# A cross-attention and FFN kernel: the setup's scans spread over later slots, the last eight tiles' low parts by VectorE

## The chip, the cores and the metric

One core of one Trainium2 chip runs the whole kernel. The metric is the device time of one execution in microseconds; lower is better. Engines are named as in the profile: PE is TensorE, DVE is VectorE, ACT is ScalarE, POOL is GpSimd, SP issues the DMAs.

## What is computed

The reference, cut to what matters (32 batches of 128 tokens, C = 512, context width 128, 16 query heads and 4 key/value heads of 32, inner width I = 2048):

```python
def reference(x, ctx, q_norm_w, k_norm_w, w_out, gate_w, up_w, down_w):
    x = x + xattn(_layernorm(x), ctx, ctx, q_norm_w, k_norm_w, w_out)
    return x + ffn(_layernorm(x), gate_w, up_w, down_w)

def xattn(q, k, v, q_norm_w, k_norm_w, w_out):
    q, k = rope(rms_norm(q, q_norm_w)), rope(rms_norm(k, k_norm_w))
    attn = softmax(where(causal, q @ k.T / sqrt(32), -1e30))   # grouped heads
    return (attn @ v) @ w_out.T

def _mx_dequant(t):                      # blocks of 32 along the last dim
    scales = maximum(max_abs(blocks) / 448, 1e-30)
    return (blocks / scales).astype(float8_e4m3fn).astype(float32) * scales

def ffn(x, gate_w, up_w, down_w):
    h = silu(_mx_dequant(x) @ _mx_dequant(gate_w).T) * (_mx_dequant(x) @ _mx_dequant(up_w).T)
    return _mx_dequant(h) @ _mx_dequant(down_w).T
```

## The kernel before

Every fp32 product is made as three fp16 matmuls, high by high, high by low and low by high (function `three`, L624 to L628). So each weight is kept in SBUF as two fp16 halves: `gate_t`, `up_t`, `down_t`, `wo_t`, first index 0 the high part and 1 the low part. The program has a setup, which quantizes and transposes the weights, and then a pipeline of 128 steps (`drive`) of attention and FFN; attention runs 16 steps ahead of FFN (`LEAD`), and 23 such leading steps are laid between the setup's slots (`early_steps`).

**The setup in slots.** There are 52 slots: gate 0 to 15, `w_out` 16 to 19, up 20 to 35, down 36 to 51, one 128x512 tile each. The engines work on a tile at different times, each in its own written order (one loop over i in each engine's block). For tile t: POOL multiplies the raw tile by the blocks' inverse scales (L909, two slots ahead), ACT takes the scaled absolute value into one of two banks (L793, one slot ahead), DVE in slot t adds and subtracts it (L1220, L1230), which rounds to fp8, POOL multiplies by the scales (L921), PE makes four 128x128 transposes into one of three banks, `bk_gate`, `bk_up`, `bk_pt` (L659), ACT copies them out as the high part (L799), PE subtracts the high part in the bank by a matmul with minus identity (L637), and ACT copies the rest out as the low part (L785). For `w_out` DVE makes the low part itself, from the bank and the high part (L1226), and no PE subtraction is needed.

**The scans.** Before its tiles can be scaled, a matrix is read whole into the space of its own result (`scan`), and DVE takes the maxima of its blocks, four reduces of 128x2048 (`look_at`, L1116), then the matrix's peak and the inverses (L1128, L1122, L1123). Gate is scanned before slot 0. `setup_item(i)` puts the rest ahead of the slot's own work: the context's maximum (L1169) and that of `w_out` (L1173) in slots 2 and 3, up in slots 5 to 8 with the inverses in 9, down in 10 to 13 with the inverses in 14. Three exchanges bring maxima of all partitions together (`EXCHANGE`): PE transposes the peaks (L643, slot `SEEN_AT`), DVE takes the top (`tops`, L1136 to L1139, slot `TOP_AT`), PE transposes it back (L646), and DVE derives factors and scales the matrix's block scales (`make_scalings`, L1147 to L1163, slot `SCALE_AT`). The first is gate's, the second that of context, `w_out` and up together, the third down's.

**The end of the setup.** The loops of PE, ACT and DVE run four slots longer than there are tiles. PE then waits for all low parts (`w_lo`, `w_lo_wo`) before the first step of `drive`, whose first work is gate matmuls into `bk_gate`; DVE waits for the same and then releases SP's `drive` (`setup_done`).

**The loads.** SP issues the norm weights and rope angles first, then gate in four parts, constants, the ring's second and third load (four raw tiles each, 1 MB), the context, `w_out`, up whole and, once the context's maximum is taken, down whole.

Of the kernel before, what the change touches and what calls it, by code (L numbers as in the profile page):

```python
# [22 lines left out]
P = 128  # L23
# [21 lines left out]
EARLY = 23  # L45
GROUP = 8


def bass_xattn_ffn(nc, x, ctx_in, q_norm_w, k_norm_w, w_out, gate_w, up_w, down_w,
# [23 lines left out]
    with ExitStack() as stack:  # L73
# [6 lines left out]
        def sem(name):  # L80
            return stack.enter_context(nc.semaphore(name))
# [153 lines left out]
        w_lo_wo = sem("w_lo_wo")  # L235
# [134 lines left out]

        def wait_lo(eng, t):
# [45 lines left out]
        def _(sp):  # L417
# [98 lines left out]

            sp.dma_start(norm_b[:, 0:NH, :].rearrange("p h d -> p (h d)"),
# [5 lines left out]
            for q in range(4):  # L523
                sp.dma_start(scan[0][:, 2048 * q:2048 * q + 2048].rearrange(rows_of, k=512),
                             gate_w.rearrange(row_major, p=P)[:, 4 * q:4 * q + 4, :]).then_inc(gate_in[q], 16)
            for dst, src in ((mask, causal), (ident, eye32), (ident16, eye16)):
# [28 lines left out]
        def _(pe):  # L555
            def step(b, c):
# [74 lines left out]
            for i in range(SLOTS + 4):  # L631
                t = i - 4
                if t >= 0 and not is_wo(t):
                    if t == 0:
                        pe.wait_ge(minus_ready, 1)
                    pe.wait_ge(w_hi, t + 1)
                    pe.matmul(t_banks[t % 3][:].rearrange("p (k r) -> p k r", k=4), minus16[:], weight_slot(t)[0](0),  # L637
                              start=False, stop=True, skip_group_check=True).then_inc(w_rest, 1)
                t = i - 2
                for n, (c0, c1) in enumerate(EXCHANGE):  # L640
                    if i == SEEN_AT[n]:
                        pe.wait_ge(su_peak, n + 1)
                        pe.transpose(bk_row[0:c1 - c0, 0:P], peak[:, c0:c1], ident[:]).then_inc(su_turned, 1)  # L643
                    if i == TOP_AT[n]:
                        pe.wait_ge(su_top, n + 1)
                        pe.transpose(bk_row[:, 256:256 + c1 - c0], spread_top[0:c1 - c0, :],  # L646
                                     ident[0:c1 - c0, 0:c1 - c0]).then_inc(su_gmax, 1)
                if 0 <= t < SLOTS:
                    if is_wo(t):
                        if t == WO_AT:  # L650
                            pe.wait_ge(wo_in, 16)
                        src = wo_raw[:, (t - WO_AT) * C:(t - WO_AT + 1) * C]
                    else:
                        pe.wait_ge(w_d, rounded(t) + 1)
                        src = wd[rounded(t) % 2]
                    if t >= 3:
                        wait_lo(pe, t - 3)
                    for n in range(4):
                        last = pe.matmul(t_banks[t % 3][:, n * P:(n + 1) * P], src[:, n * P:(n + 1) * P], ident[:],  # L659
                                         start=n == 0, stop=n == 3, is_transpose=True)  # L660
# [10 lines left out]
        def _(act):  # L671
# [107 lines left out]
            for i in range(-1, SLOTS + 4):  # L779
# [3 lines left out]
                if t >= 0 and not is_wo(t):  # L783
                    act.wait_ge(w_rest, rounded(t) + 1)
                    nc.scalar.activation(weight_slot(t)[0](1), t_banks[t % 3][:].rearrange("p (k r) -> p k r", k=4),  # L785
                                         ACT.Copy).then_inc(w_lo, 1)
# [8 lines left out]
                if 0 <= t < SLOTS:  # L795
                    act.wait_ge(w_t, t + 1)
                    src = t_banks[t % 3][:].rearrange("p (k r) -> p k r", k=4)
# [131 lines left out]
        def _(v):  # L929
# [213 lines left out]
            def make_scalings(n):  # L1143
# [5 lines left out]
                link(v.tensor_scalar(wblk[n][:, 0, :], wblk[n][:, 0, :], col(inv2, (PG, PU, PD)[n]), -2.0 ** 14,  # L1149
                                     ALU.mult, ALU.mult))  # L1150
                v.sem_inc(w_scale, 1)
# [5 lines left out]
                if n == 2:  # L1157
# [7 lines left out]
            def setup_item(i):  # L1165
# [16 lines left out]
                for n in (1, 2):  # L1182
# [5 lines left out]
            v.wait_ge(norm_in, 32)  # L1188
            link(v.tensor_reduce(col(peak, PQ), norm_b[:, 0:NH, :].rearrange("p h d -> p (h d)"), AX, ALU.max,
                                 apply_absolute_value=True))  # L1190
            link(v.tensor_reduce(col(peak, PK), norm_b[:, NH:NQK, :].rearrange("p h d -> p (h d)"), AX,
                                 ALU.max, apply_absolute_value=True))
            powers(PQ, PK + 1)

            link(v.tensor_scalar(FQ, col(inv2, PQ), -2.0 ** 9, None, ALU.mult))
            link(v.tensor_scalar(FK, col(inv2, PK), 2.0 ** 10, None, ALU.mult))
            link(v.tensor_scalar(FS, col(pow2, PQ), col(pow2, PK), 2.0 ** -19 * float(HD) ** -0.5,
                                 ALU.mult, ALU.mult))
            v.sem_inc(tab_fac, 1)
            for q in range(4):  # L1200
                v.wait_ge(gate_in[q], 16)
# [10 lines left out]
            for i in range(SLOTS + 4):  # L1212
# [9 lines left out]
                if t >= 0 and is_wo(t):  # L1222
                    v.wait_ge(w_hi, t + 1)
                    src = t_banks[t % 3][:].rearrange("p (k r) -> p k r", k=4)
                    dst, scale = weight_slot(t)
                    v.scalar_tensor_tensor(dst(1), src, scale, dst(0), ALU.mult, ALU.subtract  # L1226
                                           ).then_inc(w_lo_wo, 1)
# [4 lines left out]
            v.wait_ge(w_lo, 3 * TILES)  # L1232
            v.wait_ge(w_lo_wo, KT)
# [40 lines left out]
```

## Time and profile before

| | |
|---|---|
| device time, median of 3 runs | 1369.55 us (1368.49 to 1370.4) |
| the profiled execution's own time | 1368.93 us |
| its span, first to last instruction | 1367.1 us |
| busy, share of the span | PE 90%, DVE 81%, POOL 76%, ACT 56%, weight loads 44% |
| first gate matmul of `drive` | 217.37 us |
| mean granted PE clock | 0.963 |

Times are from the start of the span. Busy is the time in which an engine had an instruction running; a line like `[0.79 <-DMA x]` behind an instruction says that the engine was idle for so long before it, and what ended that. The chain that ended last is 68% PE over the span, and 6% of it is issue time.

### The profile page before, as it was taken

What the parts mean: (1) busy time and instruction counts of PE and PEld (TensorE: products, weight loads), DVE (VectorE), ACT (ScalarE), POOL (GpSimd) and SP (SyncE); (2) the same over time, 40 slices, a digit from 0 to 9 for tenths busy, and PEclk for the clock granted to TensorE, in tenths of its full rate; (3) what the DMA queues carried; (4) which work ended last, traced back from release to release, by engine and by line L of the source; (5) the groups of instructions that cost most, each with busy time, mean ns of one, the idle gap of its engine ahead of it and who ended that gap; (6) DMA issues with size and microseconds to landing.
All of it is one profiled execution on the core that took longest, in us unless ns stands there. A gap on an engine that the chain in (4) does not pass through costs nothing.

```text
span 1367.1 us, 26049 instructions
## 1 busy us (share of the span) xinstructions
PE 1228.1 (90%) x7302; PEld 603.8 (44%) x7302; DVE 1110.2 (81%) x2190; ACT 761.2 (56%) x1593; POOL 1037.7 (76%) x966
## 2 busy tenths in 40 slices
PE   0345558999999999999999999999999999999997
PEld 0123334444444444444444444444444444444442
DVE  7998775888888888888888888888888888876553
ACT  1458875556656555555565555665655556553221
POOL 3659995888888888888888888888788878765552
PEclk9995667999999999999999999999999999999999
DMA  9816753666566656565566665566665576663222
GB/s 315 303 56 143 175 116 76 122 130 133 124 133 133 129 127 135 129 134 129 127 127 128 132 128 128 129 136 136 129 134 127 125 123 136 128 123 82 62 55 54
DMA packets 467286, 177.40 MB, mean 130 GB/s; under 512 B 431904, under 2 KB 436384, under 8 KB 466208
## 3 DMA queue, kind: packets, MB, share of 16 engines
q1 hardware_dynamic: 467232, 176.77, 58.0%
q8 instruction: 23, 0.38, 0.1%
q14 instruction: 31, 0.25, 0.1%
HBM read 55.05 MB, written 16.78 MB: 53 GB/s over the span
## 4 chain that ended last, share of the span: by engine, by line
PE 68%; POOL 9%; DVE 7%; issue 6%; ACT 4%; DMA 2%; SPq 2%; POOLq 0%; DVEq 0%; ACTq 0%
PE bk_gate L626 7%; PE bk_gate L627 7%; PE bk_gate L628 7%; PE bk_acc L626 7%; PE bk_up L628 7%; PE bk_up L627 7%; PE bk_up L626 7%; PE bk_acc L627 7%; PE bk_acc L628 7%; PE bk_row L626 2%; PE bk_row L627 2%; PE bk_row L628 2%; PE bk_s L600 2%; POOL area L821 2%; DVE area L1116 1%
## 5 line engine op out<-in xcount | busy, mean ns | idle before, releaser
L686 ACT ACTIVATE bk_ht<-area 128x512 f32<-128x512 f32 x128 | 77.0, 602 | 290.2 <-POOL area L836 290.2
L826 POOL TENSOR_TENSOR area<-area 128x512 f16<-128x512 f32 x128 | 148.2, 1158 | 102.1 <-ACT area L715 102.1
L821 POOL TENSOR_TENSOR area<-area 128x512 f32<-128x512 f32 x128 | 135.5, 1059 | 109.2 <-DVE area L977 109.1
L626 PE MATMUL bk_acc<-down_t,area 128*128 128x512 f16 x512 | 195.1, 381 | 6.3 <-DMA area<-area 6.2
L626 PE MATMUL bk_gate<-gate_t,area 128*128 128x512 f16 x512 | 194.8, 380 | 1.8 <-DVE area L995 0.7
L628 PE MATMUL bk_acc<-down_t,area 128*128 128x512 f16 x512 | 195.1, 381 | 0.0
L627 PE MATMUL bk_acc<-down_t,area 128*128 128x512 f16 x512 | 195.1, 381 | 0.0
L627 PE MATMUL bk_gate<-gate_t,area 128*128 128x512 f16 x512 | 194.6, 380 | 0.0
L628 PE MATMUL bk_gate<-gate_t,area 128*128 128x512 f16 x512 | 194.6, 380 | 0.0
L627 PE MATMUL bk_up<-up_t,area 128*128 128x512 f16 x512 | 194.0, 379 | 0.0
L626 PE MATMUL bk_up<-up_t,area 128*128 128x512 f16 x512 | 194.0, 379 | 0.0
L628 PE MATMUL bk_up<-up_t,area 128*128 128x512 f16 x512 | 194.0, 379 | 0.0
L830 POOL TENSOR_TENSOR area<-area 128x512 f16<-128x512 f32 x128 | 168.6, 1317 | 13.3 <-ACT area L709 13.3
L696 ACT ACTIVATE area<-area 128x128 f32<-128x128 f32 x512 | 162.6, 389 | 28.6 <-DVE area L947 28.4
L836 POOL TENSOR_TENSOR area<-area 128x512 f32<-128x512 f32 x128 | 142.2, 1111 | 20.2 <-DVE area L1025 20.2
L715 ACT ACTIVATE area<-area 128x512 f16<-128x512 f32 x128 | 80.5, 629 | 133.0 <-POOL area L821 131.2
L975 DVE SCALAR_TENSOR_TENSOR area<-bk_ht,area 128x512 f32<-128x512 f32 x128 | 87.6, 684 | 71.2 <-ACT bk_ht L686 71.2
L1002 DVE SCALAR_TENSOR_TENSOR area<-bk_up,area 128x512 f32<-128x512 f32 x128 | 88.5, 691 | 32.6 <-PE bk_up L628 18.6
L995 DVE SCALAR_TENSOR_TENSOR area<-area,bk_gate 128x512 f32<-128x512 f32 x128 | 86.9, 679 | 27.4 <-ACT area L703 27.3
L941 DVE SCALAR_TENSOR_TENSOR area<-bk_s,fac,mask 128x512 f32<-128x512 f32 x128 | 93.5, 731 | 10.4 <-ACT down_t L785 6.9
L703 ACT ACTIVATE area<-bk_gate,fac 128x512 f32<-128x512 f32 x128 | 85.6, 669 | 24.3 <-PE bk_gate L628 24.2
L709 ACT ACTIVATE area<-area 128x512 f16<-128x512 f32 x128 | 80.1, 626 | 30.9 <-DMA area<-area 28.3
(180 smaller groups left out, 2765.9 us busy)
## 6 DMA issues: line engine op xcount, KB each, us to landing
area<-in_x_dram SPq DMA_DIRECT2D x64, 256.0 KB, 2.8
area<-area SPq DMA_TRANSPOSE x576, 3.1
x_scratch<-area SPq DMA_DIRECT2D x32, 256.0 KB, 2.2
area<-x_scratch SPq DMA_DIRECT2D x32, 256.0 KB, 3.0
out_dram<-area SPq DMA_DIRECT2D x32, 256.0 KB, 2.2
gate_t<-in_L_ffn_gate_w_dram SPq DMA_DIRECT2D x4, 1024.0 KB, 10.3
up_t<-in_L_ffn_up_w_dram SPq DMA_DIRECT2D x1, 4096.0 KB, 17.4
down_t<-in_L_ffn_down_w_dram SPq DMA_DIRECT2D x1, 4096.0 KB, 18.9
```

The costliest lines, as they stand in the source:

```text
L626: pe.matmul(dst, lhs_hi, rhs_hi, start=start, stop=False)
L627: pe.matmul(dst, lhs_hi, rhs_lo, start=False, stop=False)
L628: return pe.matmul(dst, lhs_lo, rhs_hi, start=False, stop=stop)
L696: last = nc.scalar.activation(sm[kc % 2][:, n, :], sm[kc % 2][:, n, :], ACT.Exp, bias=nmax[kc % 2][:, n:n + 1])
L821: nc.gpsimd.tensor_tensor(blocks(hd), blocks(yq[(c - 1) % 2]), spread(hm[(c - 1) % 2], NB), ALU.mult).then_inc(hd_ready, 1)
L826: nc.gpsimd.tensor_tensor(hdp[:, 1, :], hd, hdp[:, 0, :], ALU.subtract).then_inc(hlo_ready, 1)
L830: nc.gpsimd.tensor_tensor(pp[:, 1, :], sm[kc % 2].rearrange("p h t -> p (h t)"), pp[:, 0, :], ALU.subtract).then_inc(pl_ready, 1)
L836: nc.gpsimd.tensor_tensor(blocks(yq[c % 2]), blocks(hh32), spread(hinv[c % 2], NB), ALU.mult).then_inc(y_ready, 1)
L941: v.scalar_tensor_tensor(sm[kc % 2], bk_s[:].rearrange("p (h t) -> p h t", t=P), FS, mask[:].unsqueeze(1).broadcast_to([P, NR, P]), ALU.mu ...
L975: v.scalar_tensor_tensor(y, bk_ht[:], SNAP_FLOOR, y, ALU.max, ALU.add).then_inc(z_ready, 1)
L995: v.scalar_tensor_tensor(th, th, 1.0, bk_gate[:], ALU.add, ALU.mult).then_inc(ga_ready, 1)
L1002: v.scalar_tensor_tensor(hh32, bk_up[:], H_SCALE, th, ALU.mult, ALU.mult).then_inc(h_ready, 1)
```

## The change

It has five parts. Gate's first quarter is loaded and scanned ahead of the norm weights and their scales, and the context load is issued ahead of the ring's third load. The scan of up goes to slots 8, 10, 12 and 14 with the inverses in 15, that of down to 21, 23, 25 and 27 with the inverses in 28. Context and `w_out` get an exchange of their own (4, 6, 8), up's stands in 16, 18, 20 and down's in 29, 31, 33. The low parts of the last eight tiles (44 to 51) are made by DVE, as for `w_out` (no longer by PE and ACT), and the last tile goes to the bank `bk_acc`. Before `drive` PE waits only for the low parts of tiles 48 and 49; it waits for the last one in step 2, ahead of the down matmuls.

```diff
+LAST = 8
...
-        SEEN_AT = (0, 9, 14)
-        TOP_AT = (0, 11, 16)
-        SCALE_AT = (0, 13, 18)
-        EXCHANGE = ((PG, PG + 1), (PC, PU + 1), (PD, PD + 1))
+        SEEN_AT = (0, 4, 16, 29)
+        TOP_AT = (0, 6, 18, 31)
+        SCALE_AT = (0, 8, 20, 33)
+        SCAN_AT = (0, 8, 21)
+        EXCHANGE = ((PG, PG + 1), (PC, PO + 1), (PU, PU + 1), (PD, PD + 1))
...
+        def by_vector(t):
+            return is_wo(t) or t >= SLOTS - LAST
...
         def wait_lo(eng, t):
-            if is_wo(t):
-                eng.wait_ge(w_lo_wo, t - WO_AT + 1)
-            else:
-                eng.wait_ge(w_lo, rounded(t) + 1)
+            eng.wait_ge(w_lo_v if by_vector(t) else w_lo, lo_count(t))
+
+        def t_bank(t):
+            return bk_acc if t == SLOTS - 1 else t_banks[t % 3]
...
+            load_gate(0)
             sp.dma_start(norm_b[:, 0:NH, :].rearrange("p h d -> p (h d)"),
...
-            for q in range(4):
-                sp.dma_start(scan[0][:, 2048 * q:2048 * q + 2048].rearrange(rows_of, k=512),
+            for q in range(1, 4):
+                load_gate(q)
...
             early_steps(0, step)
-            load_ring(2)
             sp.dma_start(ctx_all.rearrange("p (b c) -> p b c", c=CK),
                          ctx_in.rearrange("b t c -> t b c")).then_inc(ctx_all_in, 16)
+            load_ring(2)
...
+                if not live and b + c == 2:
+                    wait_lo(pe, SLOTS - 1)
...
-            for i in range(SLOTS + 4):
+            for i in range(SLOTS + 2):
                 t = i - 4
-                if t >= 0 and not is_wo(t):
+                if t >= 0 and not by_vector(t):
...
-                    if t >= 3:
+                    if 3 <= t < SLOTS - 1:
                         wait_lo(pe, t - 3)
...
+                if i == SCALE_AT[3] + 1:
+                    pe.wait_ge(w_scale, 3)
...
-            pe.wait_ge(w_lo, 3 * TILES)
-            pe.wait_ge(w_lo_wo, KT)
+            for t in range(SLOTS - 4, SLOTS - 2):
+                wait_lo(pe, t)
...
-                if t >= 0 and not is_wo(t):
+                if t >= 0 and not by_vector(t):
                     act.wait_ge(w_rest, rounded(t) + 1)
...
-                for w, first in ((1, SEEN_AT[1] - 4), (2, SEEN_AT[2] - 4)):
-                    if first <= i < first + 4:
-                        if i == first:
+                for w in (1, 2):
+                    q, odd = divmod(i - SCAN_AT[w], 2)
+                    if odd == 0 and 0 <= q < 4:
+                        if q == 0:
                             v.wait_ge((up_in, down_in)[w - 1], 16)
-                        look_at(w, i - first)
-                    if i == first + 4:
+                        look_at(w, q)
+                    if i == SCAN_AT[w] + 7:
                         matrix_peak(w)
                         inverses(w, slice(0, TILES * NB))
...
             for q in range(4):
+                if q == 1:
+                    norm_scales()
                 v.wait_ge(gate_in[q], 16)
                 look_at(0, q)
...
                 t = i - 4
-                if t >= 0 and is_wo(t):
+                if t >= 0 and by_vector(t):
                     v.wait_ge(w_hi, t + 1)
...
-            v.wait_ge(w_lo, 3 * TILES)
-            v.wait_ge(w_lo_wo, KT)
+            v.wait_ge(w_lo, 3 * TILES - LAST)
+            v.wait_ge(w_lo_v, KT + LAST)
             v.sem_inc(setup_done, 1)
```

How this moves instructions, at three places. Line numbers are each program's own: L1138 is after what L1116 is before, L1251 and L1261 are L1220 and L1230. First DVE, slots 6 to 8: `area<-up_t` is a reduce of up's scan, `area<-bk_acc,area` and `area<-bk_ht,area` the two halves of a tile's rounding. Before:

```order
L1116 TENSOR_REDUCE area<-up_t 128x64
L1220 SCALAR_TENSOR_TENSOR area<-bk_acc,area 128x512
L1230 SCALAR_TENSOR_TENSOR area<-bk_acc,area 128x512
L1116 TENSOR_REDUCE area<-up_t 128x64
L1220 SCALAR_TENSOR_TENSOR area<-bk_ht,area 128x512
L1230 SCALAR_TENSOR_TENSOR area<-bk_ht,area 128x512
L1116 TENSOR_REDUCE area<-up_t 128x64
L1220 SCALAR_TENSOR_TENSOR area<-bk_acc,area 128x512
L1230 SCALAR_TENSOR_TENSOR area<-bk_acc,area 128x512
```

After, the same slots, with the second exchange's steps on DVE (`top<-bk_row`, `pow<-bk_row`):

```order
L1158 TENSOR_REDUCE top<-bk_row 2x1
L1159 TENSOR_SCALAR top<-top 2x1
L1161 TENSOR_SCALAR area<-top 2x128
L1251 SCALAR_TENSOR_TENSOR area<-bk_acc,area 128x512
L1261 SCALAR_TENSOR_TENSOR area<-bk_acc,area 128x512
L1251 SCALAR_TENSOR_TENSOR area<-bk_ht,area 128x512
L1261 SCALAR_TENSOR_TENSOR area<-bk_ht,area 128x512
L1138 TENSOR_REDUCE area<-up_t 128x64
L1169 COPY pow<-bk_row 128x2
L1170 RECIPROCAL inv<-pow 128x2
L1177 TENSOR_SCALAR fac<-inv 128x1
L1178 TENSOR_SCALAR fac<-inv 128x1
```

Three reduces stood here ahead of three tiles; one is left, and the small instructions of an exchange have come.

Second DVE again, slots 22 and 23 after the change, where `wo_t<-...` is the low part of a tile of `w_out` and `bk_s` holds attention scores:

```order
L1251 SCALAR_TENSOR_TENSOR area<-bk_acc,area 128x512
L1257 SCALAR_TENSOR_TENSOR wo_t<-bk_gate,fac,wo_t 128x4x128
L1261 SCALAR_TENSOR_TENSOR area<-bk_acc,area 128x512
L1138 TENSOR_REDUCE area<-down_t 128x64
L1251 SCALAR_TENSOR_TENSOR area<-bk_ht,area 128x512
L1257 SCALAR_TENSOR_TENSOR wo_t<-bk_up,fac,wo_t 128x4x128
L1261 SCALAR_TENSOR_TENSOR area<-bk_ht,area 128x512
L963 SCALAR_TENSOR_TENSOR area<-bk_s,fac,mask 128x512
```

The reduce of down, which stood between the scans of slots 10 to 13, is now among the leading steps' work.

Third PE, from the last leading step in the setup (`bk_s`) to the first gate matmul; `minus` is the subtraction of a high part, `ident,area` the transposes. Before:

```order
L600 MATMUL bk_s<-area 128x128 x4
L637 MATMUL bk_up<-down_t,minus 128x512
L659 MATMUL bk_gate<-ident,area 128x128 x4
L637 MATMUL bk_pt<-down_t,minus 128x512
L659 MATMUL bk_up<-ident,area 128x128 x4
L637 MATMUL bk_gate<-down_t,minus 128x512
L659 MATMUL bk_pt<-ident,area 128x128 x4
L637 MATMUL bk_up<-down_t,minus 128x512
L659 MATMUL bk_gate<-ident,area 128x128 x4
L637 MATMUL bk_pt<-down_t,minus 128x512
L637 MATMUL bk_gate<-down_t,minus 128x512
L626 MATMUL bk_gate<-gate_t,area 128x512
```

After:

```order
L618 MATMUL bk_s<-area 128x128 x4
L679 MATMUL bk_gate<-ident,area 128x128 x4
L679 MATMUL bk_up<-ident,area 128x128 x4
L679 MATMUL bk_pt<-ident,area 128x128 x4
L679 MATMUL bk_acc<-ident,area 128x128 x4
L646 MATMUL bk_gate<-gate_t,area 128x512
```

Six subtractions are gone, and tile 51's transposes stand directly ahead of the gate matmuls.

## Rows read from the trace of the kernel before

**Rows 1.** three stretches: length, busy (PE, PEld, DVE, ACT, POOL), PE clock, DMA, GB/s

```profile
28.30:98.90 70.60, 27.54 (x104) 17.73 (x104) 65.56 (x88) 31.87 (x59) 42.54 (x40) 1.00 0.55 200
98.90:145.30 46.40, 23.16 (x151) 15.38 (x151) 37.85 (x73) 39.19 (x88) 42.90 (x43) 0.56 0.62 140
145.30:210.70 65.40, 34.64 (x221) 21.81 (x221) 49.38 (x99) 51.94 (x111) 60.95 (x58) 0.66 0.58 137
```

**Rows 2.** waits, 0 to 100 us (who, for whom, total us, times, longest)

```profile
POOL area L921 <- DVE area L1230: 36.6, 12, 11.1
```

**Rows 3.** DVE by time, start (start us, us, instruction, idle before, ender)

```profile
6.73 0.69 DVE L1189 TENSOR_REDUCE peak<-area 128x1 f32<-128x512 f32 x1 [5.62 <-DMA area<-in_L_xattn_k_norm_w_dram]
...
8.78 1.46 DVE L1101 TENSOR_SCALAR pow<-pow 128x2 f32<-128x2 f32 x1
```

**Rows 4.** the SP queue by time, the four gate loads

```profile
2.61 2.51 SPq L524 DMA_DIRECT2D gate_t<-in_L_ffn_gate_w_dram  x4
```

**Rows 5.** the page, part 2: GB/s in each of 40 slices of the span

```profile
GB/s 315 303 56 143 175 116 76 122 130 133 124 133 133 129 127 135 129 134 129 127 127 128 132 128 128 129 136 136 129 134 127 125 123 136 128 123 82 62 55 54
```

**Rows 6.** POOL by time at the start, the second rope table

```profile
8.68 1.54 POOL L889 TENSOR_TENSOR rope_s<-area,sin_sb 128x640 f32<-128x640 f32 x1
```

**Rows 7.** DVE by line from 28.3 to 98.9 us, the scan of down

```profile
L1116 DVE TENSOR_REDUCE area<-down_t 128x64 f32<-128x2048 f32 x4 | 9.1, 2275 | 0.0
```

**Rows 8.** DVE by time, exchanges, inverses and slot 20

```profile
71.26 0.28 DVE L1136 TENSOR_REDUCE top<-bk_row 3x1 f32<-3x128 f32 x1
...
72.12 0.69 DVE L1220 SCALAR_TENSOR_TENSOR area<-bk_ht,area 128x512 f32<-128x512 f32 x1 [0.16 <-DVE area L1139]
...
81.67 0.16 DVE L1147 COPY pow<-bk_row 128x3 f32<-128x3 f32 x1
...
83.33 0.69 DVE L1220 SCALAR_TENSOR_TENSOR area<-bk_ht,area 128x512 f32<-128x512 f32 x1 [0.15 <-DVE fac L1155]
...
84.66 0.41 DVE L1128 TENSOR_REDUCE peak<-area 128x1 f32<-128x256 f32 x1
...
87.95 0.69 DVE L1220 SCALAR_TENSOR_TENSOR area<-bk_acc,area 128x512 f32<-128x512 f32 x1
...
90.61 0.27 DVE L1136 TENSOR_REDUCE top<-bk_row 1x1 f32<-1x128 f32 x1
...
94.81 1.20 DVE L982 SCALAR_TENSOR_TENSOR area<-area,fac 128x128 f16<-128x128 f32 x1
...
98.90 0.68 DVE L1220 SCALAR_TENSOR_TENSOR area<-bk_acc,area 128x512 f32<-128x512 f32 x1
```

**Rows 9.** DVE by time, the reduce of the context

```profile
31.87 4.42 DVE L1169 TENSOR_REDUCE peak<-down_t 128x1 f32<-128x4096 f32 x1 [0.79 <-DMA down_t<-in_ctx_dram]
```

**Rows 10.** POOL by time, a rescaling, the setup's last

```profile
210.77 1.05 POOL L921 TENSOR_TENSOR area<-area 128x512 f32<-128x512 f32 x1 [0.28 <-DVE area L1230]
```

**Rows 11.** DVE's waits from 98.9 to 145.3 us

```profile
DVE area L1220 <- ACT bk_acc L793: 2.9, 1, 2.9
DVE area L961 <- ACT area L691: 2.0, 1, 2.0
DVE area L1009 <- PE bk_qo L628: 1.2, 2, 1.0
DVE area L1220 <- ACT bk_ht L793: 1.1, 2, 0.7
```

**Rows 12.** PE by time, last transposes and first gate matmul

```profile
212.90 1.06 PE L659 MATMUL bk_gate<-ident,area 128*128 128x128 f32 x4
...
217.37 0.61 PE L626 MATMUL bk_gate<-gate_t,area 128*128 128x512 f16 x1 [0.69 <-ACT down_t L785]
```

**Rows 13.** DVE by time, the last slots of the setup

```profile
206.77 0.69 DVE L1048 TENSOR_REDUCE bk_row<-area 128x16 f32<-128x512 f32 x1 [2.30 <-ACT area L739]
...
210.00 0.69 DVE L1230 SCALAR_TENSOR_TENSOR area<-bk_ht,area 128x512 f32<-128x512 f32 x1
```

**Rows 14.** DVE by line from 98.9 to 145.3 us, one low part

```profile
L1226 DVE SCALAR_TENSOR_TENSOR wo_t<-bk_up,fac,wo_t 128x512 f16<-128x512 f32 x2 | 1.5, 740 | 0.0
```

More of the change, by code:

```diff
@@ L369, in rounded, with lo_count @@
             return min(t, WO_AT) + max(0, t - WO_AT - KT)
+        def by_vector(t):
+            return is_wo(t) or t >= SLOTS - LAST
+        def lo_count(t):
+            if by_vector(t):
+                return t - WO_AT + 1 if is_wo(t) else t - (SLOTS - LAST) + KT + 1
+            return rounded(t) + 1
         def wait_lo(eng, t):
-            if is_wo(t):
-                eng.wait_ge(w_lo_wo, t - WO_AT + 1)
-            else:
-                eng.wait_ge(w_lo, rounded(t) + 1)
+            eng.wait_ge(w_lo_v if by_vector(t) else w_lo, lo_count(t))
+        def t_bank(t):
+            return bk_acc if t == SLOTS - 1 else t_banks[t % 3]
         def slot(m):
@@ L515, in load_ring, with load_gate @@
                 sp.dma_start(ring[q % 2], src).then_inc(ring_in[q % 2], 16)
+            def load_gate(q):
+                sp.dma_start(scan[0][:, 2048 * q:2048 * q + 2048].rearrange(rows_of, k=512),
+                             gate_w.rearrange(row_major, p=P)[:, 4 * q:4 * q + 4, :]).then_inc(gate_in[q], 16)
+            load_gate(0)
             sp.dma_start(norm_b[:, 0:NH, :].rearrange("p h d -> p (h d)"),
@@ L636, in _ @@
                     pe.wait_ge(w_hi, t + 1)
-                    pe.matmul(t_banks[t % 3][:].rearrange("p (k r) -> p k r", k=4), minus16[:], weight_slot(t)[0](0),
+                    pe.matmul(t_bank(t)[:].rearrange("p (k r) -> p k r", k=4), minus16[:], weight_slot(t)[0](0),
                               start=False, stop=True, skip_group_check=True).then_inc(w_rest, 1)
@@ L655, in _ @@
                         src = wd[rounded(t) % 2]
[L656 removed]
+                    if 3 <= t < SLOTS - 1:
                         wait_lo(pe, t - 3)
                     for n in range(4):
[L659 removed]
+                        last = pe.matmul(t_bank(t)[:, n * P:(n + 1) * P], src[:, n * P:(n + 1) * P], ident[:],
                                          start=n == 0, stop=n == 3, is_transpose=True)
                     last.then_inc(w_t, 1)
+                if i == SCALE_AT[3] + 1:
+                    pe.wait_ge(w_scale, 3)
                 early_steps(i, step)
[L664 to L665 removed]
+            for t in range(SLOTS - 4, SLOTS - 2):
+                wait_lo(pe, t)
             drive(pe, step)
@@ L777, in _ @@
             last.then_inc(tab_done, 1)
-            for i in range(-1, SLOTS + 4):
+            for i in range(-1, SLOTS + 3):
                 if i == SCALE_AT[1] + 1:
@@ L1148, in make_scalings @@
                 link(v.reciprocal(inv2[:, c0:c1], pow2[:, c0:c1]))
-                link(v.tensor_scalar(wblk[n][:, 0, :], wblk[n][:, 0, :], col(inv2, (PG, PU, PD)[n]), -2.0 ** 14,
-                                     ALU.mult, ALU.mult))
-                v.sem_inc(w_scale, 1)
+                if n != 1:
+                    w = (0, 0, 1, 2)[n]
+                    link(v.tensor_scalar(wblk[w][:, 0, :], wblk[w][:, 0, :], col(inv2, c0), -2.0 ** 14,
+                                         ALU.mult, ALU.mult))
+                    v.sem_inc(w_scale, 1)
                 if n == 1:
@@ L1186, in setup_item, with norm_scales @@
                         make_scalings(n)
[L1188 to L1199, printed above, removed]
+            def norm_scales():
+                v.wait_ge(norm_in, 32)
+                link(v.tensor_reduce(col(peak, PQ), norm_b[:, 0:NH, :].rearrange("p h d -> p (h d)"), AX, ALU.max,
+                                     apply_absolute_value=True))
+                link(v.tensor_reduce(col(peak, PK), norm_b[:, NH:NQK, :].rearrange("p h d -> p (h d)"), AX,
+                                     ALU.max, apply_absolute_value=True))
+                powers(PQ, PK + 1)
+                link(v.tensor_scalar(FQ, col(inv2, PQ), -2.0 ** 9, None, ALU.mult))
+                link(v.tensor_scalar(FK, col(inv2, PK), 2.0 ** 10, None, ALU.mult))
+                link(v.tensor_scalar(FS, col(pow2, PQ), col(pow2, PK), 2.0 ** -19 * float(HD) ** -0.5,
+                                     ALU.mult, ALU.mult))
+                v.sem_inc(tab_fac, 1)
             for q in range(4):
+                if q == 1:
+                    norm_scales()
                 v.wait_ge(gate_in[q], 16)
```

16 lines of the change are left out of this document (8 added, 8 removed).

## The prediction

> **What bounds the kernel now.** I read the page first: after about 217 us PE is busy without a gap to the end, at the higher clock level. The setup ahead of it is 16% of the span, and the change touches nothing else, so a microsecond taken from the setup should be one taken from the whole. Then the stretches by engine. From 28.3 us, where slot 0 begins, to 98.9 us, slot 20, DVE is busy 65.6 of 70.6 us and POOL 42.5, ACT 31.9 [rows 1]. What looks like the engines' common pace is DVE alone: POOL's rescaling (L921) waits 36.6 us for DVE's L1230 up to 100 us [rows 2]. From slot 20 to slot 34 (98.9 to 145.3) POOL is busy 42.9 of 46.4 us and DVE 37.9; from slot 34 to slot 51's end POOL is busy 61.0 of 65.4 and DVE 49.4 [rows 1]. So the reader should see DVE's bound first, then POOL's, while DVE has 5.0, 8.5 and 16.0 us to spare in the three stretches, issue time included.
>
> **The change part by part.** Five places, in order of time; I call the slots by i, a tile's last quantizing half (L1230) its q, and its low part lo.
>
> *Start.* Gate's first quarter is loaded ahead of the norm weights, and DVE scans it before the norm scales. Now DVE is idle until 6.73 us, when the k norm weights land [rows 3]. The gate loads are issued from 2.61 us [rows 4], and the first will now go 1.9 us sooner; but it is 1 MB, and the small norm loads go behind it. What DVE does is the same, so only the landing counts. As it now starts on the larger load, I take 0.4 us sooner, between 1.4 later and 0.4 sooner: in the first slice of the page the queues moved 315 GB/s [rows 5], so 1 MB is 3.3 us, and 6.73 + 3.3 - 1.9 = 8.1. One more thing may change: a tiny tensor_scalar took 1.46 us at 8.78 and ended at 10.24 [rows 3], with POOL's product, which ran from 8.68 to 10.22 [rows 6]. After the edit POOL's first four tile products can start right after the first quarter's inverses, so they stand beside the same small instructions, and I book no gain; bound 2.1 us (two such instructions). Term: **-0.4**, from -2.5 to +1.4.
>
> The Trainium skill's page SBUF — State Buffer (Who interferes with whom) says that a DVE tensor_scalar in a two-port mode and a GpSimd instruction take one port pair as an exclusive lock, while a tensor_reduce on this chip never does; by that rule the tiny instruction waited for the product to end, and the trace agrees. It speaks against moving inverses and scalings to where POOL is busier: eight tensor_scalars at half a product (0.5 us) each, times 0.92 instead of 0.60 busy, are an estimated 1.3 us, and the total would be 1365.5 and not 1364.2.
>
> *Slots 0 to 19.* What leaves DVE: the scan of down, four reduces of 2.28 [rows 7], with issue 9.2; its peak and inverses, from 84.66 to 87.95, 3.3; the third exchange of maxima with its scalings, from 90.61 to 94.81, 4.2 [rows 8]. The context load is issued ahead of the second ring load (1 MB), so DVE's 0.8 us wait for it [rows 9] goes. Together 17.5. The scan of up only moves within the stretch (slots 5 to 8 become 8, 10, 12, 14). What comes: context and w_out get an exchange of their own, 0.9 (as from 71.26 to 72.12), and of the scaling (1.7, from 81.67 to 83.33 [rows 8]) only the copy and reciprocal are done twice, 0.4. Slot 20's quantizing would so begin at 98.9 - 17.5 + 1.3 = 82.7, if DVE never waited.
>
> Two waits come. Slots 4, 5 and 7 are left with 1.4 us of DVE work each, while POOL needs two products of 1.05 a slot [rows 10]; most of it is covered by what POOL and ACT do during the 4.4 us context reduce, and I add 0.5 (between 0 and 2.1). And after slot 15's q, L1060 of the early step needs POOL's two rope products (as [rows 6], 1.54 each) behind the rescaling, with issue 4.2 in all, beside which DVE has only the exchange's 0.9 and L982's 1.2: 2.1 us. Slot 20 at 85.3: **-13.6**, from -16.2 to -9.9. The low end has no wait; the high one has 2.1 and the whole 4.2.
>
> *Slots 20 to 33.* Here stand now the scan of down (slots 21, 23, 25, 27), its inverses (28) and the exchange (31, 33): 9.2 + 3.3 + 4.2 = 16.7 us more on DVE. The stretch took 46.4, of which DVE waited 7.2: 2.9 + 1.1 for ACT's abs, 2.0 for ACT's L691, 1.2 for PE's bk_qo [rows 11]. If the added work fills all of it, the stretch takes 46.4 - 7.2 + 16.7 = 55.9; if none, 63.1. POOL (42.9 busy) and ACT (39.2) fit in either. The 1.2 for bk_qo comes right after the slot's own work and stays; the ACT waits come from bursts of step work in single slots, and a reduce of 2.3 in every second slot lets ACT run ahead. I leave 2.0 in all: 57.9, **+11.5**, from +9.5 to +16.7. Behind PE's new wait in slot 31 (L646, now in line for DVE's spread maximum) stand slot 31's transposes and what an early step has on PE; they feed tile 29, whose high part is wanted two slots later, so they have cover; without it, one transpose, 1.1 [rows 12].
>
> The other moves cost nothing. POOL needs up's inverses at tile 20 and down's at tile 36, both made three or more slots earlier. The ring tile loaded behind the context is tile 8's, later by the context's 2 MB, 6.7 us at 315 GB/s; the context landed at 31.9 [rows 9], the ring tile follows at once, and POOL reaches tile 8 in slot 6, behind DVE's reduces of 4.4 and 2.3 and four slots of 1.4, 12 us. If that cover goes, POOL waits up to 6.7.
>
> *Slots 34 to 51.* POOL's work is unchanged and it is 93% busy [rows 1]: **0**. POOL's 4.4 us of idle are the bound; a third of it, -1.5, may go as POOL enters with no backlog.
>
> *The end.* On the clock of before, the last q ends at 210.69 [rows 13], POOL rescales at 210.77 (1.05) [rows 10], PE, ACT, PE and ACT make transposes, high part and low part tile after tile, and the first gate matmul starts at 217.37, released by the last low part L785 [rows 12]. After the change DVE makes the low parts of tiles 44 to 51, 0.74 each as its sister L1226 [rows 14], between the two quantizing halves; PE's subtraction and ACT's copy go, 8 each. Four of the eight stand in slots 48 to 51 ahead of the last q; one of these falls into DVE's wait of 2.30 ahead of L1048 [rows 13], so q ends 3 x 0.74 = 2.2 later, at 212.9. POOL 0.1 + 1.05, then transposes of tile 51 in a bank of its own, 0.1 + 1.06: the gate matmuls start at 215.2. **-2.2**, from -4.4 (the lows cost the q nothing) to -0.2. The last two low parts then lie beside matmuls of 0.61 that are needed anyway. If their cover went, they would cost 1.5.
>
> **Sum.** -0.4 - 13.6 + 11.5 + 0 - 2.2 = **-4.7 us**. The profiled execution took 1368.93 us, 1.8 more than its span, and 0.6 less than the median of the runs shown: 1364.2.
>
> **The rivals.**
> *All slack is used* (0.22): no added wait in slots 0 to 19 and none left in slots 20 to 33, and POOL's third of the idle. -0.4 - 16.2 + 9.5 - 1.5 - 2.2 = -10.8: 1358.1. For it: DVE's waits are for engines under 85% busy. Against: they are bursts, and the buffers are two tiles deep.
> *The slack stays where it is* (0.13): +16.7 in the second stretch, total +0.5: 1369.4. For it: a reduce stands ahead of its slot's quantizing, so it delays what ACT and POOL get. Against: in slots 5 to 8, with such reduces, DVE waited for nothing after the first.
> *The gate matmuls wait all the same* (0.05), the change not doing what it says: tile 51's transposes or bank hold PE until high and low part are done, 2 x 0.74: 1365.7.
> *Slower, by the low parts on DVE* (0.07): PE's transposes of tile t wait for the low part of tile t-3, which on DVE stands in slot t+1 behind its first half, the step's scores and the high part of ACT. If DVE waits for ACT as long as the low part takes, each of eight tiles costs 1.48 in the loop DVE, POOL, PE: 11.8 in place of 2.2, total +4.9: 1373.8. From 1.2 us a tile on, this makes the kernel slower. Against it: in the last slots ACT's high part comes right behind its abs, while DVE is at the first half.
>
> **How the numbers follow.** The forecast has 0.53. A measurement of this kernel can tell about 0.2%, 2.7 us. Faster by more than that: forecast (all but its upper edge, 0.50), all slack used, gate matmuls waiting: 0.77. Within: the slack that stays and the edge, 0.16. Slower: 0.07. The range takes the forecast, the gate case, the staying slack at 1369.4 and most of the used slack: 1357.0 to 1369.5; what it leaves out is the slower rival and the lower part of the faster one.
>
> **What would show it.** In the profile after: slot 20's quantizing near 85 us; four reduces of down_t between about 88 and 112; slot 34's near 143; DVE's waits in that stretch down from 7 to about 2 us; POOL over 90% busy from there on; the first gate matmul at 212.7, released by PE's own order or by DVE and not by ACT. If slot 20 comes earlier but the last q not, the slack stayed. If slot 34 is early and the gate matmuls are not, the eight low parts are at fault. It would be wrong altogether if PE showed new gaps after the setup.

## The result and the profile after

| | before | after |
|---|---|---|
| device time, median of 6 runs each | 1369.12 us (1368.49 to 1370.4) | 1356.91 us (1355.1 to 1358.99) |
| the profiled execution: time, span | 1368.93, 1367.1 | 1357.95, 1356.2 |
| first quantizing half of slot 0 | 28.34 | 26.78 |
| of slot 20 | 98.90 | 83.36 |
| of slot 34 | 145.30 | 136.60 |
| end of the last q | 210.69 | 203.85 |
| first gate matmul | 217.37 | 205.94 |
| from there to the span's end | 1149.73 | 1150.26 |

The ratio is 0.9908, 95% interval 0.9896 to 0.992: 12.2 us faster, where 4.7 was forecast. The time lies 0.1 us under the range, and next to the rival "all slack is used" (1358.1). One execution of e10, 1911.08 us at a granted clock of 0.66, is slow beside all others, and the medians here are without it.

The windows view of after, for the stretches of [rows 1] on its own clock (length, busy of PE, PEld, DVE, ACT and POOL with instructions, PE clock, DMA share, GB/s):

```profile
26.80:83.40 56.60, 29.59 (x104) 17.28 (x104) 51.73 (x75) 32.45 (x62) 42.06 (x40) 1.00 0.75 264
83.40:136.60 53.20, 23.57 (x153) 15.95 (x153) 50.55 (x89) 38.65 (x85) 43.13 (x42) 0.55 0.54 119
136.60:203.90 67.30, 33.05 (x220) 21.46 (x221) 51.21 (x104) 50.19 (x108) 61.49 (x59) 0.65 0.60 133
```

DVE's idle time in the middle stretch is 2.65 us, against 8.55 before [rows 1]; POOL's busy time is the same. DVE's three longest entries there, from the waits view (total us, times, longest), to be set against [rows 11]:

```profile
DVE area L1094 <- DVE area L1089: 0.3, 2, 0.2
DVE area L1031 <- PE bk_qo L648: 0.2, 1, 0.2
DVE area L1144 <- DVE peak L1150: 0.2, 1, 0.2
```

The others are DVE's own links. Of another engine DVE waits 0.2 us, for PE: 7.0 of the 7.2 us of waits have gone, where 5.2 were forecast. DVE by time at the places that the prediction names (start, us, instruction, idle before and its ender): the start, slot 7, L1082 behind POOL's rope products, slot 20, down's inverses and exchange, slot 34:

```profile
5.98 2.29 DVE L1138 TENSOR_REDUCE area<-gate_t 128x64 f32<-128x2048 f32 x1 [4.87 <-DMA gate_t<-in_L_ffn_gate_w_dram]
...
10.52 0.49 DVE L1121 TENSOR_SCALAR pow<-peak 128x2 uint32<-128x2 uint32 x1
11.04 1.46 DVE L1123 TENSOR_SCALAR pow<-pow 128x2 f32<-128x2 f32 x1
...
46.77 0.69 DVE L1251 SCALAR_TENSOR_TENSOR area<-bk_ht,area 128x512 f32<-128x512 f32 x1 [0.42 <-ACT bk_ht L815]
...
79.55 1.59 DVE L1082 TENSOR_TENSOR area<-area 128x640 f32<-128x640 f32 x1 [1.49 <-POOL area L874]
...
83.36 0.69 DVE L1251 SCALAR_TENSOR_TENSOR area<-bk_acc,area 128x512 f32<-128x512 f32 x1
...
112.21 0.46 DVE L1004 SCALAR_TENSOR_TENSOR area<-area,fac 128x128 f16<-128x128 f32 x1
...
114.18 0.41 DVE L1150 TENSOR_REDUCE peak<-area 128x1 f32<-128x256 f32 x1
...
117.36 0.69 DVE L1251 SCALAR_TENSOR_TENSOR area<-bk_acc,area 128x512 f32<-128x512 f32 x1 [0.15 <-DVE area L1145]
...
126.84 0.47 DVE L1161 TENSOR_SCALAR area<-top 1x128 f32<-1x128 f32 x1
127.46 0.69 DVE L1251 SCALAR_TENSOR_TENSOR area<-bk_ht,area 128x512 f32<-128x512 f32 x1 [0.16 <-DVE area L1161]
...
132.23 0.15 DVE L1169 COPY pow<-bk_row 128x1 f32<-128x1 f32 x1
...
132.61 0.35 DVE L1173 TENSOR_SCALAR area<-area,inv 128x256 f32<-128x256 f32 x1
...
134.25 0.69 DVE L1251 SCALAR_TENSOR_TENSOR area<-bk_ht,area 128x512 f32<-128x512 f32 x1
...
135.59 0.68 DVE L983 TENSOR_TENSOR area<-area 128x512 f16<-128x512 f32 x1
...
136.60 0.68 DVE L1251 SCALAR_TENSOR_TENSOR area<-bk_acc,area 128x512 f32<-128x512 f32 x1
```

And the end, first DVE's last two low parts, then PE up to the first gate matmul, to be set against [rows 12, 13]:

```profile
205.15 0.69 DVE L1257 SCALAR_TENSOR_TENSOR down_t<-bk_pt,down_t 128x512 f16<-128x512 f32 x1
206.81 0.69 DVE L1257 SCALAR_TENSOR_TENSOR down_t<-bk_acc,down_t 128x512 f16<-128x512 f32 x1 [0.97 <-ACT down_t L821]
```

```profile
201.61 1.09 PE L679 MATMUL bk_up<-ident,area 128*128 128x128 f32 x4 [3.19 <-DVE down_t L1257]
203.40 1.09 PE L679 MATMUL bk_pt<-ident,area 128*128 128x128 f32 x4 [0.70 <-DVE down_t L1257]
205.03 1.12 PE L679 MATMUL bk_acc<-ident,area 128*128 128x128 f32 x4 [0.54 <-POOL area L943]
205.94 0.63 PE L646 MATMUL bk_gate<-gate_t,area 128*128 128x512 f16 x1
```

The gate matmul has no wait: tile 51's transposes stand ahead of it, the last low part ends at 207.50, 1.6 us after it began. PE did wait 3.19 and 0.70 us for low parts, of tiles 46 and 47, ahead of tiles 49 and 50, as the slower rival described, but what ends the chain is tile 51, whose bank is its own and whose transposes POOL releases.

### The profile page after: what moved, and what is told of

Read it like the earlier page. It is cut to its first block, busy times and chain, and to the rows that moved or that the text cites. A ratio compares the mean times of both kernels' runs of the same rounds, so it can differ in the third digit from the quotient of the medians.

```text
span 1356.2 us, 26045 instructions
## 1 busy us (share of the span) xinstructions
PE 1225.8 (90%) x7296; PEld 602.6 (44%) x7296; DVE 1111.4 (82%) x2203; ACT 757.2 (56%) x1585; POOL 1038.9 (77%) x966
## 4 chain that ended last, share of the span: by engine, by line
PE 67%; DVE 11%; POOL 9%; issue 7%; ACT 3%; DMA 2%; POOLq 0%; DVEq 0%; ACTq 0%; SPq 0%
PE bk_acc L646 6%; PE bk_gate L646 6%; PE bk_up L648 6%; PE bk_up L646 6%; PE bk_gate L647 6%; PE bk_up L647 6%; PE bk_gate L648 6%; PE bk_acc L648 6%; PE bk_acc L647 6%; DVE area L1138 2%; PE bk_row L646 2%; PE bk_row L647 2%; PE bk_row L648 2%; PE bk_s L618 2%; POOL area L843 2%
## 5 line engine op out<-in xcount | busy, mean ns | idle before, releaser
L731 ACT ACTIVATE area<-area 128x512 f16<-128x512 f32 x128 | 80.2, 626 | 28.3 <-DMA area<-area 26.0
```

## The experiments

The kernel before was run beside each group; each ratio is against it. Slot starts and the first gate matmul are read from DVE's and PE's timelines. Before's own median in the three groups is 1368.70, 1369.43 and 1369.42, so where two changed kernels of different groups are set side by side, up to 0.7 us of the difference can be that. One profiled run is one sample: the unchanged kernel after began its gate matmuls at 205.94 in one and at 205.16 in another.

### The three parts, each alone

**e1_start_only**: the kernel before with gate's first quarter loaded and scanned first. The load order of context and ring stays as it was.

```diff
+            load_gate(0)
             sp.dma_start(norm_b[:, 0:NH, :]...
...
+                if q == 1:
+                    norm_scales()
```

> The kernel before with gate's first quarter loaded and scanned ahead of the norm weights, nothing else. Theory A (the parts add up, each as large as the two traces show it): slot 0 begins 1.6 us sooner, near 26.8 us, and the time falls by 1.6. Theory B (the forecast's sizes hold, and the rest of the gain needs all parts together): slot 0 at 27.9, time down by 0.4.

Measured: 1368.85, ratio 0.9998 (0.999 to 1.0007), no difference. Slot 0 began at 27.60 (0.74 sooner), slot 8 at 58.30 (0.31), slot 20 at 98.61 (0.29), the gate matmuls at 216.99 (0.38). The gain shrinks where the context lands; DVE by time:

```profile
31.41 4.42 DVE L1174 TENSOR_REDUCE peak<-down_t 128x1 f32<-128x4096 f32 x1 [1.07 <-DMA down_t<-in_ctx_dram]
45.05 2.29 DVE L1121 TENSOR_REDUCE area<-up_t 128x64 f32<-128x2048 f32 x1 [0.41 <-DMA up_t<-in_L_ffn_up_w_dram]
```

Before, the first wait was 0.79 [rows 9]. So a sooner start meets the loads that come next, and of the two it was the context that took more (0.28 us of wait, up 0.13). Slot 0 lies between the two theories' values. Theory A's 1.6 us are out; whether the 0.38 us at the gate matmuls, theory B's size, reach the end cannot be told at this noise.

**e2_spread_only**: the kernel before with the new tables, the separate exchange of context and `w_out`, and the context load ahead of the ring load.

```diff
-        SEEN_AT = (0, 9, 14)
+        SEEN_AT = (0, 4, 16, 29)
...
+        SCAN_AT = (0, 8, 21)
...
-            load_ring(2)
             sp.dma_start(ctx_all...
+            load_ring(2)
```

> The kernel before with the scans, exchanges and the context load moved as in the change, the start and the low parts as before. Theory A (DVE's added work in slots 20 to 33 fills all of its waits there and meets shorter port waits): slot 20 at 85.0, slot 34 at 138.2, 53.2 between them, time down by 7 us. Theory B (2 us of waits stay and the added work costs as before): 57.9 between them, time down by 2 us.

Measured: 1361.99, ratio 0.9945 (0.9933 to 0.9958), 6.7 us of the 12.2. Slot 20 at 85.69, slot 34 at 138.94: 53.25 us for the middle stretch, as in after and not the 57.9 of the prediction. The first gate matmul is at 211.59, 5.8 sooner.

**e3_end_only**: the kernel before with the low parts of tiles 44 to 51 by DVE, tile 51 in `bk_acc`, and PE waiting for tiles 48 and 49 alone.

```diff
+LAST = 8
...
-            pe.wait_ge(w_lo, 3 * TILES)
-            pe.wait_ge(w_lo_wo, KT)
+            for t in range(SLOTS - 4, SLOTS - 2):
+                wait_lo(pe, t)
```

> The kernel before with the last eight low parts on DVE, tile 51 in its own bank and the early gate matmuls, nothing else. Theory A: the last quantizing half ends 2 us later, the first gate matmul 2.1 us behind it instead of 6.7, time down by 2.7. Theory B (the low parts on DVE only cost nothing where DVE comes rested out of the spread scans): the last half is 5 us later or more, time unchanged or up.

Measured: 1364.46, ratio 0.9964 (0.9952 to 0.9976), 4.2 us. In the profiled run the gate matmuls begin 2.93 sooner, at 214.44, and the span is 3.5 shorter. The other 0.6 lies behind the first gate matmul and is looked at in the last section. The three parts alone sum to -0.1 + 6.7 + 4.2 = 10.8 us of medians, of the 12.2 together. The start, which alone gave nothing, is the likely rest: e9 below takes it out of the changed kernel.

**e4_gate_waits**: the changed kernel, PE waiting for all low parts.

```diff
-            for t in range(SLOTS - 4, SLOTS - 2):
-                wait_lo(pe, t)
+            wait_lo(pe, SLOTS - 1)
```

> The changed kernel, but PE waits for the last low part (tile 51) before the gate matmuls. If letting the gate matmuls go first is worth what the trace shows: first gate matmul at 207.5 instead of 205.9, time up by 1.6. Rival (the first steps wait for the other engines anyway, so PE gains nothing by an early start): time the same, and in the changed kernel PE waits by as much more in its first steps.

Measured: 1358.39, ratio 0.9919 (0.9906 to 0.9932), 1.5 over the median of after. PE by time, the wait in its place:

```profile
205.07 1.11 PE L679 MATMUL bk_acc<-ident,area 128*128 128x128 f32 x4 [0.55 <-POOL area L942]
207.60 0.61 PE L646 MATMUL bk_gate<-gate_t,area 128*128 128x512 f16 x1 [1.42 <-DVE down_t L1256]
```

The wait of 1.42 us is about the 1.5 that the prediction gave as the price of that cover. The medians' difference of 1.5 agrees with it, though the two intervals overlap. The rival is out: up to 260 us PE waits 1.0 us for DVE in after (0.7 and 0.3), and 1.1 in e4 beside this wait, so what it gained is not lost again in the first steps.

### Where slack is left

**e5_extra_mid** and **e6_extra_late**: the changed kernel with four more reduces of 2.3 us each on DVE, in slots 26 to 32, or in 36 to 42. Their results go to a space that is no longer read; they are pure extra work.

```diff
+                if i in (26, 28, 30, 32):
...
+                    k = (i - 26) // 2
+                    link(v.tensor_reduce(wblk[0][:, 0, 64 * k:64 * k + 64], blocks(gate_t[:, 0, k, :]), ...
```

> The changed kernel with four more reduces of 128x2048 on DVE (of gate's finished high parts, into gate's block scales, which nobody reads any more; the result is not used) ahead of slots 26, 28, 30 and 32, about 2.3 us each. If DVE has no slack left in slots 20 to 33 (revised theory), slot 34 comes 9.2 us later, near 145.8, and most of it reaches the end: 1365 to 1366. If slack of some 5 us were left there (the forecast's reading), slot 34 would be 4 to 6 us later and the time 1361 to 1363.

> The same four reduces ahead of slots 36, 38, 40 and 42, where DVE waits about 9 us for ACT and PE between slots 34 and 44. If POOL and ACT set the pace there, the last quantizing half comes 2 to 4 us later and the time is 1359 to 1361. If DVE's waits cannot be filled (a reduce ahead of its slot delays the others as much), 9.2 us later: 1366.

Measured: e5 1365.82, ratio 0.9975 (0.9965 to 0.9985), 8.9 us over after for 9.1 of reduces; slot 34 9.7 later, at 146.31. e6 1358.67, ratio 0.9917 (0.9901 to 0.9934), 1.8 over after; slot 44 1.2 later, the first gate matmul 3.2 later, at 209.10. By the medians the same work costs nearly its whole length in slots 20 to 33 and a fifth of it behind slot 34; by the first gate matmul a third. DVE's waits there in after, and then in e6:

```profile
DVE bk_row L1070 <- ACT area L761: 3.2, 1, 3.2
DVE area L1251 <- ACT bk_acc L815: 3.1, 2, 1.8
DVE area L1031 <- PE bk_qo L648: 1.4, 1, 1.4
DVE area L1251 <- ACT bk_ht L815: 1.0, 1, 1.0
```

```profile
DVE area L1257 <- ACT bk_ht L815: 1.0, 1, 1.0
```

The reduces took the place of 7.7 us of waits. So DVE bounds the middle stretch with nothing to spare, and behind slot 34 it is not the bound.

**e7_late_down**: the changed kernel, scan of down three slots later and its exchange and scalings behind slot 34's own half.

```diff
-        SEEN_AT = (0, 4, 16, 29)
-        TOP_AT = (0, 6, 18, 31)
-        SCALE_AT = (0, 8, 20, 33)
-        SCAN_AT = (0, 8, 21)
+        SEEN_AT = (0, 4, 16, 32)
+        TOP_AT = (0, 6, 18, 34)
+        SCALE_AT = (0, 8, 20, 35)
+        SCAN_AT = (0, 8, 24)
```

> The changed kernel with the scan of down in slots 24, 26, 28 and 30, its inverses in 31 and its exchange in 32, 34 and 35 instead of 29, 31 and 33: the scaling (2.0 us) leaves the DVE-bound stretch for the one where DVE waits, the top (1.1) stands at slot 34. If DVE is the bound up to slot 34 and has slack behind it: slot 34 one to three us sooner, time down by 1 to 3 us from the changed kernel's. Rival: POOL or PE wait for the later inverses and the later exchange, time up.

Measured: 1354.88, ratio 0.9893 (0.9876 to 0.9909). Slot 34 at 134.35, 2.25 sooner, about the 2.0 us of scalings that are now behind it; from slot 34 to slot 44 it takes 36.3 us with them and 36.9 and 36.1 without, in the two profiled runs of after, so there they cost nothing that can be told. The gate matmuls begin at 204.08.

**e8_last4**: `LAST = 4` in place of 8.

> The changed kernel with LAST = 4: tiles 44 to 47 get their low parts from PE and ACT again, 48 to 51 from DVE. If the low parts between the halves of slots 48 to 51 delay the last tile as the sum had it, the last half ends 1.8 us sooner and the first gate matmul 1 to 2 us sooner. Rival: PE's subtractions and ACT's copies of tiles 44 to 47 hold up the transposes of 48 to 51 by as much, time the same or up by 1 to 2.

Measured: 1355.21, ratio 0.9895 (0.9878 to 0.9911); the gate matmuls begin at 205.62, inside what after's own two profiled runs differ by, and the last q ends at 203.53, 0.3 and 0.5 sooner than in these two and not 1.8. A gain is not shown.

### The start and the load order in combination, and a better version

**e9_no_start**: the changed kernel without its first part. **e10_no_swap**: the ring load ahead of the context load again. **e11_best**: `LAST = 4` and the tables of e7. **e12_after_again**: the changed kernel as it is, on the same chip.

> The changed kernel with the start as before: norm weights first, then gate in four parts, and DVE's norm scales ahead of the first scan. By itself the earlier start was worth nothing (the whole load of up held it up). If it counts in the changed kernel, where up's scan begins later than its load lands, slot 0 is 1.6 us later and so is everything: 1358.5, with the changed kernel at 1356.9. Rival (it is lost there too): the same time as the changed kernel.

> The changed kernel with the ring's third load ahead of the context again. If the context load sets slot 2, DVE waits there 1 to 2.5 us, nothing catches up before slot 34, and the time rises by 1 to 2.5. Rival: slack up to slot 20 takes it, same time.

> The later scan of down (24 to 30, exchange in 32, 34, 35) and LAST = 4 together. If they act in different stretches, their 2.0 and 1.7 us add: 1353.2. Rival (both move the same last slots): no better than the better of them alone, 1354.9.

> The changed kernel unchanged, on the same chip as the three others, as their yardstick: 1356.9, ratio 0.991.

| | median | ratio, interval | slot 0 | slot 20 | slot 34 | gate matmul |
|---|---|---|---|---|---|---|
| e9 | 1358.66 | 0.992 (0.9907 to 0.9934) | 28.11 | 85.29 | 138.55 | 207.46 |
| e10 | 1358.69 | 0.992 (0.9904 to 0.9936) | 26.80 | 86.15 | 139.40 | 208.27 |
| e11 | 1353.31 | 0.9885 (0.987 to 0.99) | 26.74 | 83.38 | 134.38 | 202.79 |
| e12 | 1356.15 | 0.9901 (0.9886 to 0.9917) | 26.72 | 83.34 | 136.59 | 205.16 |

Without the start the kernel loses 2.5 us of the median, as without the new load order; either interval overlaps that of e12. The traces are firmer up to the gate matmuls: without the start slot 0 is 1.39 us later, slot 20 1.95 and the gate matmul 2.30. (The two profiled executions as a whole, e9's and e12's, are equal, 1355.5 us of span, as what lies behind the gate matmuls took 2.3 us less in e9; of this more in the last section.) Alone on the old kernel the start gave nothing that could be told. The load order is what makes the difference. In e10, with the start but the old order:

```profile
31.62 4.42 DVE L1193 TENSOR_REDUCE peak<-down_t 128x1 f32<-128x4096 f32 x1 [2.08 <-DMA down_t<-in_ctx_dram]
```

With the start 1.5 us sooner than in the kernel before, this wait is 1.3 us longer than there [rows 9], so most of the gain is lost at the context. In after DVE waits for no DMA between slot 0 and the gate matmuls. The expectation of e9 put the loss down to the load of up, which e1 shows as the smaller part. e11 is the fastest kernel here, 2.8 us under e12 by the medians and 2.4 sooner at the gate matmul; its interval against the kernel before overlaps that of e12, so of the two, the traces say more than the ratios. Over e7 it is 1.3 us sooner at the gate matmul and 1.6 by the medians, in another group and with overlapping intervals; that `LAST = 4` adds to the later scan is not shown.

## Why the prediction was right in direction and wrong in size

The time moved the way that was forecast, DVE sets the pace up to slot 34 as the prediction had it, and the two small waits that it added came. What failed is a size. Against the span, -10.9 us, by the prediction's own steps:

| step | forecast | measured |
|---|---|---|
| start | -0.4 | -1.6 |
| slots 0 to 19 | -13.6 | -14.0 |
| slots 20 to 33 | +11.5 | +6.8 |
| from slot 34 to the first gate matmul | -2.2 | -2.7 |
| from there to the end | 0 | +0.5 |

**The step that failed is slots 20 to 33**, and the measured value lies under even its low end, +9.5. It makes 4.7 of the 6.2 us that the forecast is short of the span's 10.9; the start makes 1.2, and the rest is small. Its mechanism was right (e5: DVE bounds the stretch), its price was too high in three terms. (1) It left 2.0 us of waits; 0.2 are left: -1.8. (2) It added 16.7 us of work; it is 15.5: -1.2. The exchange with its scalings was priced at 4.2 from the one of before [rows 8]. In after they take 1.1 (126.36 to 127.46) and 2.0 (132.23 to 134.25). The 4.2 held a 0.41 us wait for PE, which in after lies beside the slot's work, and two tensor_scalars that ran beside POOL. In the trace before they are these, against 0.47 and 0.35 in after:

```profile
91.08 0.81 DVE L1139 TENSOR_SCALAR area<-top 1x128 f32<-1x128 f32 x1
...
92.69 0.77 DVE L1149 TENSOR_SCALAR area<-area,inv 128x256 f32<-128x256 f32 x1
```

(3) It held the old work at its old length. Two of DVE's subtractions with fp16 output were long beside POOL before and short in after, at the same count of elements: L961 1.57 (L983 now 0.68) and L982 1.23 (L1004 now 0.46), -1.7. L1060, behind L982, went the other way, 0.89 and as L1082 1.25 (0.57 us of a POOL product left when it began, where it was 0.20): +0.4. These terms come to -4.3; the other 0.4 is in the small gaps between instructions (where a wait of 2.87 went, the next half came 2.95 sooner). 11.5 becomes 6.8.

How long these subtractions take goes by where POOL stands when they begin. The first of them, DVE and POOL of before:

```profile
143.39 1.57 DVE L961 TENSOR_TENSOR area<-area 128x512 f16<-128x512 f32 x1 [1.99 <-ACT area L691]
```

```profile
143.37 1.05 POOL L921 TENSOR_TENSOR area<-area 128x512 f32<-128x512 f32 x1
```

It started 0.02 us after POOL's product and took 0.9 longer than L983 did. In after L983 started 0.16 before POOL's L943, and there it is POOL's instruction that is long, 1.43 in place of 1.05:

```profile
135.75 1.43 POOL L943 TENSOR_TENSOR area<-area 128x512 f32<-128x512 f32 x1 [0.66 <-DVE area L1261]
```

The second, L982, before, and the product that L1004 (112.21) met in after:

```profile
121.49 1.23 DVE L982 SCALAR_TENSOR_TENSOR area<-area,fac 128x128 f16<-128x128 f32 x1
```

```profile
121.53 1.05 POOL L909 TENSOR_TENSOR area<-area 128x512 f32<-128x512 f32 x1
```

```profile
111.47 1.05 POOL L931 TENSOR_TENSOR area<-area 128x512 f32<-128x512 f32 x1
```

L982 began within 0.04 us of a product and ended 0.14 behind its end. L1004 began 0.74 into one, with 0.31 of it left, and ended 0.15 behind its end. So it is in the other runs: with 0.48 of a product left this instruction took 0.63 (e4, at 142.83), with 0.73 left 0.87 (e11, at 141.76), with 1.00 left 1.16 (e1, at 121.39), and 0.35 with no product running (e5, at 114.54). For L961's shape the lengths are 0.76, 1.10 and 1.57 with 0.21 (e3), 0.56 (e7) and 1.03 us left (before), the rest and some 0.54 each time. Neither pair was tested alone by an edit of its own; e3 comes near it, as its order of DVE's instructions in this stretch is that of before. There:

```profile
143.37 0.76 DVE L975 TENSOR_TENSOR area<-area 128x512 f16<-128x512 f32 x1 [1.79 <-ACT area L705]
```

The stretch took 45.39 us in place of 46.40. So 0.8 us of (3) came in e3 without any of the moved work, by POOL's product standing 0.2 us otherwise. The prediction had no way to see which way this would fall, and as it fell to the good side in after and in e2, this part of the size is luck. The Trainium skill's page SBUF — State Buffer (Who interferes with whom) says that a DVE instruction with two SBUF inputs contends with a GpSimd instruction that reads SBUF, and that issue order decides which one is held up; the rows of L961, L983 and L943 agree, and so do those of L1004. The prediction's sentence on that page had the opposite sign for the moved tensor_scalars, an estimated 1.3 us more; those of the exchange got shorter, with 0.4 and 0.2 us of a product left when they began where it had been 0.7 and 0.6. POOL's share of busy time (0.92 before, 0.81 in after) tells less than where its products stand.

**Start.** -0.4 was its upper bound without any change of the small instructions. The load landed at 5.98 in place of the norm weights' 6.73, -0.75. The rest came from small tensor_scalars: L1121 took 0.49 for 0.98 before, and gate's second inverses 0.20 for 0.52, while L1123 took 1.46 again beside the second rope product. The prediction had booked no gain there and given a bound of 2.1, inside which the 0.8 lie. So this term, too, was too small, by 1.2, and inside its range. That a sooner start is worth its length only with the context load moved (e1, e10) the prediction does not say; it had both in one sum.

**Slots 0 to 19.** 0.4 from the forecast. L1082 waited 1.49 us for POOL where 2.1 was forecast, slot 7 waited 0.42 where 0.5 was. e10 prices the load order at 2.1 us of DVE wait, and at 2.8 us at slot 20; before, the wait was 0.8 with a later start.

**The end.** The gate matmuls came 2.09 us after the last q (2.3 forecast, 6.68 before). From slot 34 to the last q it took 67.25 against 65.39, +1.9 where +2.2 was forecast; e6 shows DVE has slack in that stretch, but the last slots' low parts stand directly ahead of the q. The part's whole, by e3 2.9 at the gate matmul, was forecast 2.2: 0.5 of that lies in the q (2.2 forecast, 1.66 in e3: 212.35 for 210.69) and 0.2 behind it.

**The rivals.** "All slack is used" came true in slots 20 to 33, not in 0 to 19 (both small waits came) and not behind slot 34. "The slack stays" is out (e5). "The gate matmuls wait" is out by the rows above, and e4 shows what it would have cost. "Slower" needed low parts that hold up the q; PE was held up, but the q came 1.9 us late and not 11.8. Its bound of 1.2 us a tile is that of a loss clear of the 2.7 us that can be told; by the prediction's own sum the kernel would have been slower from 0.9 on.

## What to carry to other kernels

When work is moved on an engine, price it by its own length and not by the stretch that it filled where it stood: a wait or a neighbour's port in that stretch doesn't move with it. If the moved work fills waits, take a case in which all of them go as seriously as one that keeps some; here four reduces, the inverses and an exchange, laid over slots 21 to 33, left 0.2 us of 7.2. And an earlier start can be eaten by the wait for the next load on the queue, as in e1 and e10, so the two are to be tried together before either is dropped.

## What was not expected of the hardware

The first gate matmuls of `drive` take 0.63 us, at a granted clock of 0.50, and the later ones 0.38, at 1.00 (windows 206 to 208 and 209 to 211 us of after). How many take 0.63 varies: 7 before (and one of 0.48), 6 in after (the sixth of 0.59), 3 in e3 (and one of 0.53), 2 in e11 (and one of 0.51), 12 in e4. In e1 and e2 the first two take 0.38 to 0.40, and those of 0.63 come behind them. The longer ones begin 0.43 us apart in place of some 0.21, so three or four more of them are under a microsecond, and from 2 to 12 is some 2 us. From the first gate matmul to the end of the span it took 1149.73 us before, 1150.26 in after and 1150.34 in its second profiled run; over all runs it lies between 1147.28 (e5) and 1150.34, with the same work in each but for the last low parts, which in some lie behind the first gate matmul. The long matmuls alone don't explain these, as after has fewer of them than before. Part of it is PE's waits in that stretch, for DMA and DVE: by the waits view 9.2 us in after and 9.3 in its second run, 7.5 in e5 and 7.3 in e8 (1148.48). So up to 3.1 us of any comparison of two profiled executions here lies behind the setup, more than most of the effects above, and no run was made to find where it comes from. That is why the parts are told by slot starts and the first gate matmul, and the whole by medians.

The profiled execution of after is 1.0 us over its median and that of before 0.2 under, which is why the spans differ by 10.9 and the medians by 12.2.
